# Two products with one sparse-looking dense matrix on one core: 28 chunks moved from plain fp32 matmuls to split ones, in an order written as a table

## The chip, the cores and the metric

One Trainium2 chip, one core of it. The metric is device time in microseconds (us), the median of several executions. Engines are named as in the profile: PE is TensorE's matmul and PEld its weight load, DVE is VectorE, ACT is ScalarE, POOL is GpSimd, and SP is the engine that issues most DMAs.

## The reference, cut to what matters

`adj` is a 10000 x 10000 fp32 matrix, `x` is 10000 x 128. Two layers, one after the other:

```
h  = relu(layernorm(x))
x1 = x + relu(adj @ (items @ Wi.T + bi) + h @ Wu.T + bu)
d  = rowsum(adj) ** -0.5            (0 where the row sum is 0)
h2 = relu(layernorm(x1))
out = x1 + (d * (adj @ (d * h2))) @ W.T + bl
```

So `adj` is multiplied twice, by `items` and then by `d * h2`, and its rows are summed once. The second product of a column block needs h2 of the rows with the same numbers, so it can start only when those rows of the first product are done.

## The kernel before, in words

`adj` lies transposed in memory and is cut into 20 row blocks (b) of 512 rows by 20 column blocks (k) of 512 columns; the last block in each direction is 272 wide. One (b, k) piece is a **chunk**, 128 partitions x 2048 fp32 (1 MB), and one `Step`. The first pass goes over all 400 chunks, row block after row block; its steps have `turn` 0 to 19. In it, a row block b also takes the second product of the columns k < min(b, 10), whose h2 exists already, into a PSUM bank `part_ps`, which is saved to memory at the end of the row block (L383, L387). The second pass (turn 20 to 39) loads the 255 chunks that are left again, finishes the second product and adds the saved part (L598).

There are three kinds of chunks in the first pass:

- **native** (N): PE multiplies the raw fp32 chunk by the fp32 items, 4 tiles, two matmul records each (L665). Neither ACT nor DVE has to prepare the chunk, but it stays in its raw buffer until PE is done with it.
- **single** (S): ACT rounds the chunk to the shorter fp32r type (`a_hi`, L319), DVE subtracts to get the rest (`a_lo`, L485, the "split"), and PE does three fp32r matmuls for each tile: hi x hi, hi x lo (L673, L675) and lo x hi (L682), 12 in all.
- **double** (D): like a single one, and the same split chunk is also multiplied by h2, so 24 matmuls.

The chunk k = 19 has half the tiles: 7 matmuls instead of 12. Each of the two split buffers (`SPLIT`) is free for ACT again when PE has done the matmuls with `a_hi` of the split two before (`a_hi_used`), and there are five raw buffers (`RAW`). SP loads chunk g when chunk g-5 has been released (L238 to L253): a native one by PE, a split one by DVE's split, and both by the row sums.

Every chunk of the first pass is also summed for the row sums: DVE adds three quarters of it into PSUM (`acc`, L514; L509 and L511 for the first two of a row block), and POOL adds the last quarter (`acc_plane`, L298). POOL starts a native chunk as soon as the sum of the chunk before is done, and a split chunk when its split is done. DVE folds the four at the end of a row block (L519 to L523).

Each engine runs through the list of steps in order, and does at fixed positions (`pos`, 0 to 19) of a row block what belongs to the row block before or to this one: at pos 1 ACT copies the two PSUM results (L379, L383), and at pos 2 stores the part (L387); at pos 4 PE multiplies by the weights (L703, L705); at pos 7 DVE makes x1 (L576 to L588); at pos 10 and pos 12 DVE does the layernorm statistics and their factors (L535 to L571, the Newton step at L565 to L568); at pos 13 ACT waits for those factors and applies them (L359, L366), at pos 14 it scales h2 (L391), at pos 15 it stores h2 (L402); at pos 16 PE transposes. So at pos 13 ACT stands still, with the splits of pos 14 and later behind it, until DVE has finished pos 12.

The items and h2 are used in split form as well. A **conversion** (ACT L329, DVE L472) makes it in place for one column block, a few steps ahead of its first use. An item block that is still used natively can't be converted before its last native use; the wait for it is at L465.

Which chunk is native is said by `is_native`: k = 11, 14 and 17 always (these items are never converted), and k = 1 to 9 as long as b <= k; 114 chunks. `order_of` (L42 to L70) makes the order of the kinds in a row block by a rule: a running `lead` that singles lower by 1.8 and natives and doubles raise by 1.2 and 0.9, with the double whose h2 is newest at the end.

```
row block  0  NNSSNNSNSNNSNSNNSNSN
row block  5  NDSSNNSDNSNSDNSNDSND
row block  8  NDSSDNSDNSDDSNSDNSDD
row block 10  NDSSDDSNDSDDSNDDSDSD
row blocks 11 to 19  NDSSDDSDNSDDSDNSDDSD
```

Of the kernel before, what the change touches and what calls it, by code (L numbers as in the profile page):

```python
# [15 lines left out]
STAY_NATIVE = (11, 14, 17)  # L16


def is_native(b, k):
    return k in STAY_NATIVE or (1 <= k <= 9 and b <= k)  # L20

# [19 lines left out]

def order_of(b):  # L42

    doubles = [k for k in range(NB) if k < min(b, EARLY)]
    natives = [k for k in range(NB) if is_native(b, k)]
    singles = [k for k in range(NB) if k not in doubles and k not in natives]
    tail = [doubles.pop()] if b and b <= EARLY else []
    order, lead = [], 0.0
    total = len(doubles) + len(natives) + len(singles)
    d, n, s = len(doubles), len(natives), len(singles)  # L50
    while len(order) < total:

        def due(rest, whole):
            return len(rest) / whole if rest else -1.0
        if singles and (lead >= 0 and len(order) > 1 or not order and not natives):
            order.append(singles.pop(0))
            lead -= 1.8
        elif due(doubles, d) > due(natives, n) and order:
            order.append(doubles.pop(0))
            lead += 0.9  # L60
        elif natives:
            order.append(natives.pop(0))
            lead += 1.2
        elif doubles:
            order.append(doubles.pop(0))
            lead += 0.9
        else:
            order.append(singles.pop(0))
            lead -= 1.8
    return order + tail  # L70
# [60 lines left out]
conversions = []  # L131
for k in PLAIN:
    if is_native(0, k):
        first = step_at(1, k + 1, k)
        conversions.append(Conversion(1, k, first.g - 8, first.g))
    else:
        first = step_at(1, 0, k)
        conversions.append(Conversion(1, k, max(0, first.g - 2), first.g))
# [10 lines left out]
def gnn_kernel(nc, adj, adj_last, items, xs, wi, wu, w, bi, bu, bl, out):  # L149
# [7 lines left out]
    def sb(name, shape, dt=f32):  # L157
        return nc.alloc_sbuf_tensor(name, shape, dt)
# [9 lines left out]
    acc_plane = sb("acc_plane", [128, R])  # L168
    s_t = sb("s_t", [128, R])
    x_in = sb("x_in", [128, C * F + C])  # L170
    h0_t = sb("h0_t", [128, R])
    part = sb("part", [128, R])
# [5 lines left out]
    res = sb("res", [128, C, F])  # L178

# [52 lines left out]
    with block:  # L232
# [75 lines left out]
        def _(act):  # L308
# [31 lines left out]
            def norms(turn, pos, user, tail):  # L340
# [10 lines left out]
                if pos == 13:  # L351
                    act.wait_ge(norm_ready, turn + 1)
                    if tail:
                        if n > EARLY and n < NB - 1:
                            act.wait_ge(h2_stored, 16 * (n - EARLY))
# [17 lines left out]
            def tail1(n, pos):  # L373
                cols = min(R, N - n * R)
                if pos == 1:
                    act.wait_ge(chunk_used, LAST_STEP[n].g + 1)
                    if n:
                        act.wait_ge(nat_ready, n)
                    nc.scalar.activation(s_t[:, 0:cols], s_ps[n % 2][:, 0:cols], ACT.Copy).then_inc(s_ready, 1)  # L379
                    if n:  # L380
                        if n > 1:
                            act.wait_ge(part_stored, 16 * (n - 1))
                        nc.scalar.activation(part[:, 0:cols], part_ps[:, 0:cols], ACT.Copy).then_inc(  # L383
                            part_saved, 1)
                if pos == 2 and n:
                    act.wait_ge(part_saved, n)
                    act.dma_start(part_dram[n, :, 0:cols], part[:, 0:cols]).then_inc(part_stored, 16)  # L387
# [24 lines left out]
            def load_part(b):  # L412
                cols = min(R, N - b * R)
                act.wait_ge(part_stored, 16 * (NB - 1))
                act.wait_ge(s_ready, NB + b)
                act.dma_start(part[:, 0:cols], part_dram[b, :, 0:cols]).then_inc(part_loaded, 16)
# [37 lines left out]
        def _(dve):  # L454
# [8 lines left out]
            def convert(c):  # L463
                dve.wait_ge(feat_hi_ready, c.number + 1)
                if c.p == 1 and is_native(0, c.k):  # L465
                    dve.wait_ge(chunk_used, step_at(1, c.k, c.k).g + 1)
# [324 lines left out]
```

## Time and profile before

| | us |
|---|---|
| median of 3 runs | 2307.08 (2305.97 to 2307.35) |
| the profiled execution's own time | 2308.77 |
| its span in the profile | 2307.0 |
| PE busy | 2278.5 (99%) |
| DVE busy | 2058.7 (89%) |
| ACT busy | 1149.2 (50%) |
| POOL busy | 434.3 (19%) |

1.8 us of the execution's own time lie around the span. The first pass takes the span to 1602.84 us (the copy at L379 at the start of turn 20), the rest is the second pass. The copy at L379 is at pos 1 of each row block, and its start times mark the row blocks in the windows below: row block 1 is 78.07 to 145.92 us, row block 10 is 767.82 to 859.92 us.

### The profile page before, as it was taken

The page shows a single profiled execution, that of the slowest core. Times are in us where ns is not written, and L with a number is a line of the kernel's source. Part 1 is how long each engine was busy: PE and PEld are TensorE (multiplying, and loading weights), DVE is VectorE, ACT ScalarE, POOL GpSimd, SP SyncE. Part 2 cuts the span into 40 slices and gives each one's busy share as a digit, 9 for nine tenths or more (in the row PEclk, how much of TensorE's full clock was granted, in tenths as well). Part 3 has the DMA queues.
Part 4 walks back from the last instruction along what each step waited for, and adds up shares of the span by engine and source line. Part 5 has one row for each costly group of instructions (what it writes and reads, how often), then busy time and mean ns, then how long its engine had stood idle before and what let it go on. Part 6 is the DMA issues. An engine that isn't in the chain of part 4 may idle for free.

```text
span 2307.0 us, 25911 instructions
## 1 busy us (share of the span) xinstructions
PE 2278.5 (99%) x9680; PEld 1734.6 (75%) x9680; DVE 2058.7 (89%) x1854; ACT 1149.2 (50%) x900; POOL 434.3 (19%) x348
## 2 busy tenths in 40 slices
PE   8999999999999999999999999999999999999999
PEld 4566666677777777877877877788788888888887
DVE  7988989898999888898998899898888888888888
ACT  3233343434444444344344344445766766666665
POOL 2323322222223222222222222221000000000000
PEclk9999999999999999999999999999999999999999
DMA  9988777776776766776776776767999999999998
GB/s 383 352 302 333 303 286 285 276 286 270 271 258 252 265 218 247 269 256 245 275 254 244 273 258 244 265 228 277 371 399 406 399 401 396 413 406 410 410 408 303
DMA packets 118205, 714.89 MB, mean 310 GB/s; under 512 B 13120, under 2 KB 14144, under 8 KB 38208
## 3 DMA queue, kind: packets, MB, share of 16 engines
q1 hardware_dynamic: 98928, 679.72, 77.3%
q10 hardware_dynamic: 19152, 33.53, 4.0%
q8 instruction: 76, 1.25, 0.2%
q14 instruction: 49, 0.40, 0.0%
HBM read 695.45 MB, written 17.74 MB: 309 GB/s over the span
## 4 chain that ended last, share of the span: by engine, by line
PE 83%; DVE 8%; ACT 3%; issue 3%; DMA 2%; SPq 0%; ACTq 0%; DVEq 0%
PE s_ps L682 18%; PE s_ps L673 17%; PE s_ps L675 17%; PE s_ps L665 12%; PE part_ps L675 5%; PE part_ps L673 5%; PE part_ps L682 5%; DVE a_lo L485 3%; DVE acc L514 3%; ACT a_hi L319 2%; DMA feat_f<-items 1%; DMA raw<-adj 1%; PE nat L725 1%; PE nat L705 1%; PE nat L703 1%
## 5 line engine op out<-in xcount | busy, mean ns | idle before, releaser
L319 ACT ACTIVATE a_hi<-raw 128x2048 fp32r<-128x2048 f32 (+1 forms) x541 | 1010.0, 1876 | 816.3 <-PE part_ps L675 279.5
L485 DVE TENSOR_TENSOR a_lo<-raw,a_hi 128x2048 fp32r<-128x2048 f32 (+3 forms) x541 | 1167.1, 2162 | 206.1 <-ACT a_hi L319 202.6
L673 PE MATMUL s_ps<-a_hi,feat 128*128 128x512 f32 (+1 forms) x2084 | 839.9, 404 | 9.3 <-ACT a_hi L319 9.0
L675 PE MATMUL s_ps<-a_hi,feat 128*128 128x512 f32 (+1 forms) x2084 | 801.3, 386 | 0.0
L298 POOL TENSOR_TENSOR acc_plane<-acc_plane,raw 128x512 f32<-128x512 f32 (+1 forms) x340 | 433.4, 1275 | 1164.6 <-DVE a_lo L485 1096.5
L514 DVE TENSOR_TENSOR acc<-acc,raw 128x1536 f32<-128x1536 f32 (+1 forms) x360 | 620.4, 1723 | 6.8 <-DVE acc L514 0.5
L682 PE MATMUL s_ps<-a_lo,feat 128*128 128x512 f32 (+1 forms) x2084 | 560.2, 389 | 10.9 <-DVE a_lo L485 9.9
L673 PEld LDWEIGHTS s_ps<-a_hi,feat 128*128 128x128 f32 x2084 | 392.8, 188 | 109.1 <-issue 21.2
L682 PEld LDWEIGHTS s_ps<-a_lo,feat 128*128 128x128 f32 x2084 | 379.9, 188 | 110.2 <-DVE a_lo L485 38.8
L675 PEld LDWEIGHTS s_ps<-a_hi,feat 128*128 128x128 f32 x2084 | 393.1, 189 | 91.9 <-issue 18.6
L665 PE MATMUL s_ps<-raw,feat_f 128*128 128x512 f32 (+1 forms) x912 | 405.4, 590 | 2.4 <-DMA raw<-adj 2.4
L665 PEld LDWEIGHTS s_ps<-raw,feat_f 128*128 128x128 f32 x912 | 172.5, 191 | 179.0 <-issue 169.1
L673 PE MATMUL part_ps<-a_hi,feat 128*128 128x512 f32 (+1 forms) x580 | 221.4, 384 | 0.0
L675 PE MATMUL part_ps<-a_hi,feat 128*128 128x512 f32 (+1 forms) x580 | 221.4, 384 | 0.0
L682 PE MATMUL part_ps<-a_lo,feat 128*128 128x512 f32 (+1 forms) x580 | 151.2, 383 | 0.0
L673 PEld LDWEIGHTS part_ps<-a_hi,feat 128*128 128x128 f32 x580 | 109.5, 189 | 21.3
L675 PEld LDWEIGHTS part_ps<-a_hi,feat 128*128 128x128 f32 x580 | 109.4, 189 | 21.2
L682 PEld LDWEIGHTS part_ps<-a_lo,feat 128*128 128x128 f32 x580 | 107.0, 188 | 21.2
L379 ACT ACTIVATE s_t<-s_ps 128x512 f32<-128x512 f32 (+1 forms) x20 | 11.7, 586 | 88.7 <-PE part_ps L682 81.2
L359 ACT ACTIVATE feat_f<-x1d,shift,rs 128x128 f32<-128x128 f32 x43 | 17.8, 483 | 64.1 <-DVE shift L571 64.1
L329 ACT ACTIVATE feat<-feat_f 128x512 fp32r<-128x512 f32 x37 | 22.8, 616 | 32.7 <-DMA feat_f<-items 32.7
L350 ACT ACTIVATE root<-rec 128x12 f32<-128x12 f32 (+2 forms) x21 | 4.4, 211 | 67.6 <-DVE rec L555 67.6
(67 smaller groups left out, 689.2 us busy)
## 6 DMA issues: line engine op xcount, KB each, us to landing
raw<-adj SPq DMA_DIRECT2D x624, 1024.0 KB, 6.9
raw<-adj_last SPq DMA_DIRECT2D x30, 544.0 KB, 4.4
x_and_d<-x1d ACTq DMA_DIRECT2D x20, 258.0 KB, 5.3
x_in<-x_and_d ACTq DMA_DIRECT2D x20, 258.0 KB, 10.3
feat_f<-items SPq DMA_DIRECT2D x20, 256.0 KB, 9.8
x_in<-xs ACTq DMA_DIRECT2D x20, 256.0 KB, 2.8
out<-res ACTq DMA_DIRECT2D x20, 256.0 KB, 7.6
part_of_second<-part ACTq DMA_DIRECT2D x18, 256.0 KB, 2.0
```

What stands on the lines that cost most here:

```text
L298: nc.gpsimd.tensor_tensor(plane, plane, raw[:, st.slot, 3 * n:4 * n], ALU.add).then_inc(plane_summed, 1)
L319: nc.scalar.activation(a_hi[:, st.s % SPLIT, 0:st.width], raw[:, st.slot, 0:st.width], ACT.Copy).then_inc(a_hi_ready, 1)
L329: nc.scalar.activation(feat[c.hi][:], feat_f32[c.lo][:], ACT.Copy).then_inc(feat_hi_ready, 1)
L485: nc.vector.tensor_tensor(a_lo[:, st.s % SPLIT, 0:width], raw[:, st.slot, 0:width], a_hi[:, st.s % SPLIT, 0:width].bitcast(f32), ALU.subtr ...
L514: nc.vector.tensor_tensor(here, here, planes_of(st), ALU.add).then_inc(summed, 1)
L665: last = nc.tensor.matmul(out_, feat_f32[lo][:, t], raw[:, st.slot, t * n:t * n + n], start=opens and t == 0, stop=closes and t == C - 1)
L673: nc.tensor.matmul(out_, feat[lo][:, t], high[:, t * n:t * n + n], start=opens and t == 0, stop=False)
L675: last = nc.tensor.matmul(out_, feat[hi][:, t], high[:, t * n:t * n + n], start=False, stop=False)
L682: last = nc.tensor.matmul(out_, feat[hi][:, t], low[:, t * n:t * n + n], start=False, stop=closes and not st.tail and t == C - 1)
L703: nc.tensor.matmul(nat[:, c * F:(c + 1) * F], s_t[:, c * P:(c + 1) * P], wi_sb[:], start=True, stop=False)
L705: last = nc.tensor.matmul(nat[:, c * F:(c + 1) * F], h0_t[:, c * P:(c + 1) * P], wu_sb[:], start=False, stop=True)
L725: last = nc.tensor.matmul(nat[:, c * F:(c + 1) * F], s_t[:, c * P:(c + 1) * P], w_sb[:], start=True, stop=True)
```

## The change

28 native chunks become split ones (singles): two in each of row blocks 0 to 5, 7 and 8, and one in each of row blocks 6 and 9 to 19. The items of k = 14 are now converted too, so there is one conversion more, and one more buffer for the low half. The order of the kinds in a row block is looked up in a table, with one string for each row block 0 to 10, one for 11 to 18 and one for 19. A conversion of an item is placed two steps after its last native use at the earliest, and 8 steps ahead of its first split use otherwise.

The number of natives, doubles and singles in row blocks 0 to 10 goes from 12/0/8, 12/1/7, 11/2/7, 10/3/7, 9/4/7, 8/5/7, 7/6/7, 6/7/7, 5/8/7, 4/9/7, 3/10/7 to 10/0/10, 10/1/9, 9/2/9, 8/3/9, 7/4/9, 6/5/9, 6/6/8, 4/7/9, 3/8/9, 3/9/8, 2/10/8, and in 11 to 19 from 3/10/7 to 2/10/8.

The buffer `part` goes: ACT puts the part to be stored into `res`, and the second pass loads it into `acc_plane`. The waits follow: the copy at pos 1 waits for the store of h2 (L402) in place of the store of the last part, and the write of h2 into `res` at pos 13 waits for the store of the part.

```diff
-STAY_NATIVE = (11, 14, 17)
+STAY_NATIVE = (11, 17)
+NATIVE_UNTIL = {9: 10, 8: 8, 7: 7, 6: 7, 5: 5, 4: 4, 3: 3, 2: 2}
 def is_native(b, k):
-    return k in STAY_NATIVE or (1 <= k <= 9 and b <= k)
+    return k in STAY_NATIVE or b < NATIVE_UNTIL.get(k, 0)
+ORDERS = [
+    "NSNSSSNSNSSNNNNSSNNS",
+    "NNSSNSNSNNSNNSNNSSSD",
+    "DSSSNSSNNNSNNSNNSNSD",
+    "SSNDSSSNNNSDSNNNSNSD",
+    "NSDSNSDNSNSSNSNSDNSD",
+    "NSDSDSNDSNSDNSNNSSDS",
+    "NDSSNDSNDSNSDSNSDNSD",
+    "SSDSSDNSDDNNDSNSDSSD",
+    "NDSSSSNDDDSDSDNSDSDS",
+    "NDSSDSSNDDDSNDSDSDDS",
+    "NDSSDSDDSNDDSDDSDSSD",
+    "NDSSSDSDDSNDDDSSDSDD",
+    "SSSDSSNDDDDDDDSNSDSD",
+]
 def order_of(b):
-...
+    kinds = {"D": [k for k in range(NB) if k < min(b, EARLY)],
+             "N": [k for k in range(NB) if is_native(b, k)]}
+    kinds["S"] = [k for k in range(NB) if all(k not in ks for ks in kinds.values())]
+    return [kinds[c].pop(0) for c in ORDERS[min(b, 11) if b < NB - 1 else 12]]
 for k in PLAIN:
-...
+    first = next(st for st in STEPS if st.p == 1 and st.k == k and not st.native)
+    whole = [st for st in STEPS[:first.g] if st.k == k]
+    if whole:
+        LAST_WHOLE[k] = whole[-1]
+        place = max(first.g - 8, whole[-1].g + 2)
+        conversions.append(Conversion(1, k, place, first.g))
     else:
         conversions.append(Conversion(1, k, max(0, first.g - 2), first.g))
@@ scalar, pos 13
-                        if n > EARLY and n < NB - 1:
-                            act.wait_ge(h2_stored, 16 * (n - EARLY))
+                        if EARLY <= n < NB - 1:
+                            act.wait_ge(part_stored, 16 * n)
@@ scalar, pos 1
-                        if n > 1:
-                            act.wait_ge(part_stored, 16 * (n - 1))
-                        nc.scalar.activation(part[:, 0:cols], part_ps[:, 0:cols], ACT.Copy)
+                        if EARLY < n:
+                            act.wait_ge(h2_stored, 16 * (n - EARLY))
+                        nc.scalar.activation(part_out[:, 0:cols], part_ps[:, 0:cols], ACT.Copy)
@@ vector, convert
-                if c.p == 1 and is_native(0, c.k):
-                    dve.wait_ge(chunk_used, step_at(1, c.k, c.k).g + 1)
+                if c.p == 1 and c.k in LAST_WHOLE:
+                    dve.wait_ge(chunk_used, LAST_WHOLE[c.k].g + 1)
```

## Rows read from the trace of the kernel before

**Rows 1.** The page: busy time of each engine over the span.

```profile
PE 2278.5 (99%) x9680; PEld 1734.6 (75%) x9680; DVE 2058.7 (89%) x1854; ACT 1149.2 (50%) x900; POOL 434.3 (19%) x348
```

**Rows 2.** Windows: stretch, length, busy and (instructions) by engine, PEclk, DMA share, GB/s.

```profile
23.00:78.00 55.00, 52.77 (x160) 29.42 (x160) 52.58 (x53) 17.48 (x18) 22.01 (x16) 1.00 1.02 409
...
78.07:145.92 67.85, 67.85 (x228) 40.68 (x227) 63.56 (x68) 23.39 (x26) 22.10 (x17) 1.00 0.89 336
145.92:215.70 69.78, 69.78 (x244) 43.65 (x243) 61.84 (x68) 24.40 (x27) 22.45 (x17) 1.00 0.83 313
215.70:288.62 72.92, 72.59 (x260) 46.40 (x259) 64.51 (x67) 25.86 (x28) 22.12 (x17) 1.00 0.77 296
288.62:363.33 74.71, 74.49 (x276) 49.39 (x275) 67.62 (x70) 27.79 (x29) 22.45 (x17) 1.00 0.79 291
363.33:441.42 78.09, 76.62 (x292) 52.36 (x291) 69.84 (x71) 29.59 (x30) 21.89 (x17) 1.00 0.74 283
441.42:519.25 77.83, 77.83 (x308) 55.58 (x307) 71.17 (x72) 31.62 (x31) 22.20 (x17) 1.00 0.73 277
519.25:599.95 80.70, 80.39 (x324) 58.42 (x323) 73.86 (x73) 33.56 (x32) 21.93 (x17) 1.00 0.73 277
599.95:684.02 84.07, 82.43 (x340) 61.41 (x339) 76.37 (x74) 35.62 (x34) 21.97 (x17) 1.00 0.70 259
684.02:767.82 83.80, 83.80 (x356) 64.55 (x355) 78.89 (x76) 37.53 (x34) 22.00 (x17) 1.00 0.71 264
767.82:859.92 92.10, 88.93 (x372) 69.56 (x371) 78.82 (x75) 39.44 (x35) 21.94 (x17) 0.96 0.64 232
...
859.92:1547.19 687.27, 687.26 (x2969) 539.66 (x2968) 628.68 (x585) 305.69 (x265) 176.00 (x136) 1.00 0.71 254
...
1547.19:1602.84 55.65, 52.11 (x379) 48.91 (x377) 47.77 (x74) 27.25 (x34) 13.20 (x18) 1.00 0.71 240
1602.84:1667.40 64.56, 59.52 (x261) 47.42 (x260) 56.54 (x61) 46.83 (x42) 0.00 (x0) 0.97 0.97 376
```

**Rows 3.** The chain that ended last, row block 1: four matmuls, one native chunk.

```profile
101.77 0.91 PE s_ps L682 x4
102.68 3.43 PE s_ps L665 x8
```

**Rows 4.** Timeline of DVE: three sums running; a split and its sum.

```profile
120.36 5.50 DVE L514 TENSOR_TENSOR acc<-acc,raw 128x1536 f32<-128x1536 f32 x3
...
1053.03 2.28 DVE L485 TENSOR_TENSOR a_lo<-raw,a_hi 128x2048 fp32r<-128x2048 f32 x1
1055.22 1.76 DVE L514 TENSOR_TENSOR acc<-acc,raw 128x1536 f32<-128x1536 f32 x1
```

**Rows 5.** Timeline of ACT and DVE at the start: the first conversion, first split.

```profile
12.91 0.63 ACT L329 ACTIVATE feat<-feat_f 128x512 fp32r<-128x512 f32 x1 [10.89 <-DMA feat_f<-items]
18.55 2.29 DVE L485 TENSOR_TENSOR a_lo<-raw,a_hi 128x2048 fp32r<-128x2048 f32 x1 [1.11 <-ACT a_hi L319]
```

**Rows 6.** Timeline around position 13 of row block 10, four engines.

```profile
830.22 0.80 PE L673 MATMUL s_ps<-a_hi,feat 128*128 128x512 f32 x1 [3.17 <-ACT a_hi L319]
825.18 0.49 ACT L359 ACTIVATE feat_f<-x1d,shift,rs 128x128 f32<-128x128 f32 x1 [8.52 <-DVE shift L571]
823.41 1.13 DVE L567 TENSOR_SCALAR newt<-newt 128x12 f32<-128x12 f32 x1
823.24 1.28 POOL L298 TENSOR_TENSOR acc_plane<-acc_plane,raw 128x512 f32<-128x512 f32 x1 [0.43 <-DVE acc L514]
```

**Rows 7.** Two lines of DVE by source: duration ns min/median/max.

```profile
L567 DVE TENSOR_SCALAR newt<-newt x21: 171/173/1153, 55.1 to 1644.1; 128x12 f32<-128x12 f32 x19, 128x4 f32<-128x4 f32 x1, 128x8 f32<-128x8 f32 x1
L485 DVE TENSOR_TENSOR a_lo<-raw,a_hi x541: 727/2289/2295, 18.5 to 2300.1; 128x2048 fp32r<-128x2048 f32 x157, 128x1024 fp32r<-128x1024 f32 x14, 128x1088 fp32r<-128x1088 f32 x9, 128x544 fp32r<-128x544 f32 x1
```

**Rows 8.** DMA issues: KB each, us from issue to landing.

```profile
part_of_second<-part ACTq DMA_DIRECT2D x18, 256.0 KB, 2.0
scaled_h<-res ACTq DMA_DIRECT2D x9, 256.0 KB, 6.0
```

More of the change, by code:

```diff
@@ L39, in __init__ @@
         self.second = p == 2 or k < min(b, EARLY)
-def order_of(b):
[L44 to L70, printed above, removed]
+ORDERS = [
[13 more added lines that the diff above has]
+]
+def order_of(b):
+    kinds = {"D": [k for k in range(NB) if k < min(b, EARLY)],
+             "N": [k for k in range(NB) if is_native(b, k)]}
+    kinds["S"] = [k for k in range(NB) if all(k not in ks for ks in kinds.values())]
+    return [kinds[c].pop(0) for c in ORDERS[min(b, 11) if b < NB - 1 else 12]]
 STEPS = []
@@ L131 @@
 conversions = []
+LAST_WHOLE = {}
 for k in PLAIN:
-    if is_native(0, k):
-        first = step_at(1, k + 1, k)
-        conversions.append(Conversion(1, k, first.g - 8, first.g))
+    first = next(st for st in STEPS if st.p == 1 and st.k == k and not st.native)
[3 more added lines that the diff above has]
+        place = max(first.g - 8, whole[-1].g + 2)
+        assert place < first.g, (k, first.b)
+        conversions.append(Conversion(1, k, place, first.g))
     else:
-        first = step_at(1, 0, k)
         conversions.append(Conversion(1, k, max(0, first.g - 2), first.g))
@@ L168, in gnn_kernel @@
     acc_plane = sb("acc_plane", [128, R])
+    part = acc_plane
     s_t = sb("s_t", [128, R])
@@ L171, in gnn_kernel @@
     h0_t = sb("h0_t", [128, R])
-    part = sb("part", [128, R])
     x1d = sb("x1d", [128, C * F + C])
@@ L178, in gnn_kernel @@
     res = sb("res", [128, C, F])
+    part_out = res[:].rearrange("p c f -> p (c f)")
     wi_sb, wu_sb = sb("wi_sb", [128, F]), sb("wu_sb", [128, F])
@@ L380, in tail1 @@
                     if n:
-                        if n > 1:
-                            act.wait_ge(part_stored, 16 * (n - 1))
-                        nc.scalar.activation(part[:, 0:cols], part_ps[:, 0:cols], ACT.Copy).then_inc(
+                        if EARLY < n:
+                            act.wait_ge(h2_stored, 16 * (n - EARLY))
+                        nc.scalar.activation(part_out[:, 0:cols], part_ps[:, 0:cols], ACT.Copy).then_inc(
                             part_saved, 1)
@@ L386, in tail1 @@
                     act.wait_ge(part_saved, n)
-                    act.dma_start(part_dram[n, :, 0:cols], part[:, 0:cols]).then_inc(part_stored, 16)
+                    act.dma_start(part_dram[n, :, 0:cols], part_out[:, 0:cols]).then_inc(part_stored, 16)
                 if pos == 14:
@@ L415, in load_part @@
                 act.wait_ge(s_ready, NB + b)
+                act.wait_ge(rows_summed, NB)
                 act.dma_start(part[:, 0:cols], part_dram[b, :, 0:cols]).then_inc(part_loaded, 16)
```

## The prediction

> **What bounds the kernel now.** I read the busy times first: PE is busy for 2278.5 us of a span of 2307.0, DVE for 2058.7 [rows 1]. So PE sets the time and DVE is close behind it, and the question is in which stretches they change places. The windows, one for each row block, answer that [rows 2]. In row blocks 11 to 18 (859.92 to 1547.19) PE is busy for 687.26 of 687.27 us, 85.9 us a row block, and DVE for 628.68, 78.6 a row block: DVE has 7.3 us to spare in each. In row block 1 it is busy for 63.56 of 67.85 us, and from 23 to 78 us, in row block 0, for 52.58 of 55.00, with PE at 52.77 and a DMA share of 1.02: there all three are full.
>
> The length of a row block follows a rule. A native chunk costs PE 3.43 us, and four matmuls of a split one 0.91 us, so a single chunk 12 x 0.2275 = 2.73 us and a double one 5.46 [rows 3]. From one row block to the next a native chunk and a second product are exchanged for a split chunk with one: 5.46 - 3.43 = 2.0 us more. Row blocks 1, 2, 6 and 9 lie on 67.85 + 2.0 x (b - 1) us within 0.1 (67.85, 69.78, 77.83, 83.80), but 3, 4 and 7 are 1.1, 0.9 and 0.9 above it, 5 and 8 2.2 each, and 10 is 6.3 above its 85.85 [rows 2]. All six, and none of the others, have a native chunk at pos 13.
>
> The rows around pos 13 of row block 10 show why. POOL begins to sum that native chunk at 823.24, as soon as the chunk before is summed, and just then DVE works on the layernorm factors of pos 12: an operation that takes 173 ns at the median takes 1.13 us there, up to POOL's end. ACT has waited 8.52 us for these factors, its splits of the next chunks stand behind that wait, and PE, done with the native chunk, waits for a_hi for 3.17 us [rows 6, 7]. The granted clock of that row block is 0.96 in place of 1.00 [rows 2]: some 3 us in which PE ran at 1.2 instead of 2.4 GHz, after that wait. The Trainium skill (SBUF — State Buffer, Who interferes with whom) says that a DVE operation with two SBUF inputs, or in a 2-port mode, and a GpSimd one that reads SBUF share a port pair, and that the one that comes second waits for the whole of the other. By that rule the trace agrees: 0.96 us longer.
>
> **The change, part by part.**
>
> *PE.* 28 chunks go from 3.43 to 2.73 us, 0.70 us each, and the one in row block 19, which is 272 wide, saves about half. That is 1.4 us in a row block that loses two natives, 0.7 in one that loses one, 27 x 0.7 + 0.4 = 19.3 in all. The number of second products stays.
>
> *DVE.* Each of the 28 chunks is split now: 2.20 us more, the distance from the split at 1053.03 to the sum at 1055.22 [rows 4]. It was summed before and still is. One conversion is new and several move (row block 0 has 10 in place of 8; 1 and 7 one more each; 5, 8 and 9 one fewer), at 0.6 us each, the length of the one on ACT [rows 5]; DVE's is taken alike. To DVE's measured busy time of each row block I add that, and 1.0 us for short gaps: three sums that follow each other take 5.50 us, 0.11 more for each than 1.76 [rows 4], and the linked small operations leave more. ACT takes 1.9 us for each new split; at 50% busy [rows 1] it has room except at pos 13.
>
> What each engine then needs, by row block:
>
> 1: PE 66.45, DVE 63.56 + 4.4 + 0.6 + 1.0 = 69.6. 2: 68.45, 67.2. 3: 70.45, 69.9. 4: 72.45, 73.0. 5: 74.45, 74.6. 6: 77.15, 74.4. 7: 78.45, 79.9. 8: 80.45, 81.2. 9: 83.15, 81.5. 10: 85.15, 82.0. 11 to 18: 85.2, 81.8 each.
>
> So up to row block 8, except in 6, the two engines are level, where DVE had 4 to 8 us to spare. Two engines that hand work to each other through two buffers don't both run full. The trace has this from two sides. Where DVE has 5 us or more to spare and no native chunk stands at pos 13, a row block is 0 us over PE's need (row blocks 2, 6, 9). The first row block of the second pass, in which both are nearly full, has 64.56 us for 59.52 of PE: 5.0 over. From 23 to 78 us, with the DMA full too, it is 2.2 over [rows 2]. The nearest of these to a level row block is the last, with the DMA as a third load that row blocks 3 to 8 don't have (0.70 to 0.79). I take 1.5 us over the larger need in a level row block, and 0.6 where 1.6 us or more are left (6, 9, 10); the ends 0 and 5.0 are kept for the range.
>
> Row blocks 1 to 3: what DVE needs together, 206.7, is more than PE's 205.35 (row block 1 starts with DVE late from row block 0, so I add them up); with 4.5 on it 211.2, against 210.55 now: +0.65.
> Row blocks 4 to 10: 74.5 + 76.1 + 77.75 + 81.4 + 82.7 + 83.75 + 85.75 = 561.95 against 571.30: -9.35. This has the waits at pos 13 in it: in the new table only row blocks 0 and 3 have a native chunk at pos 13, so those of 4, 5, 7, 8 and 10 go, and what is late there next is DVE itself.
> Row blocks 11 to 18: 3.4 us are left to DVE, and the three doubles at pos 11 to 13 cover ACT's 4.5 us of pos 13 and 14 with 5.46 us of PE each. Eight times 0.7: -5.6. The bounds are this and +4, from row block 19, where DVE is at 47.77, PE at 52.11, and 3.5 us are lost [rows 2]: 0.5 for each.
>
> *Row block 0.* Two splits and two conversions more, 4.4 + 1.2 = 5.6 us for DVE, which is full from 23 us on. Against that, a single chunk stands at pos 1 now. The first split of before starts at 18.55; the first conversion starts at 12.91 [rows 5], and with 0.6 and 1.9 us on ACT behind it the new first split can start at 15.4: 3.1 us earlier. +2.5. The bounds are -1.4, if PE or the DMA set the end, and +5.6, if the early start brings nothing: the split at pos 1 comes ahead of the first sum, which releases the raw buffers of chunks 0 and 1, and SP's sixth load is queued behind that.
>
> *Row block 19:* one native fewer, -0.4; three singles at its start can add a wait or the row of doubles take one away, so within 2 us either way. The first row block of the second pass and all behind it issue the same work.
>
> *The shared buffer.* At pos 1 ACT now waits for a store of h2 that was issued at pos 15. Six chunks, at least 16 us, lie between, and it lands in 6.0 us. At pos 13 ACT waits for the part stored at pos 2, which lands in 2.0 us [rows 8]. With the store slower than 16 us, the copy of the part, and PE's next double chunk behind it, would be late. In the second pass the part is loaded into the buffer of the row sums, whose last use was a row block earlier. Nothing for either.
>
> Sum: 2.5 + 0.65 - 9.35 - 5.6 - 0.4 = -12.2 us. The profiled execution, 2308.77, would become 2296.6; it lies 1.7 above the median of 2307.08, so the median becomes 2295.
>
> **The rivals.**
>
> *DVE keeps up everywhere.* The table is written for each row block, and could place natives and doubles so that PE never waits. Then every row block is at PE's need: -1.4, 205.35 - 210.55 = -5.2, 551.25 - 571.30 = -20.05, -5.6 and -0.4, together -32.65: 2274. For it: row blocks 2, 6 and 9 are exactly there now. Against it: there DVE had more than 5 us to spare, and row blocks 4, 7 and 8 are over PE's need by count alone. Chance 0.21.
>
> *The gains are eaten up.* Over by 3.2 us instead of 1.5 in the seven level row blocks (1 to 5, 7, 8) adds 12, and nothing is left: 2307. Chance 0.14.
>
> *DVE becomes the bound, and the kernel is slower.* If the level row blocks lose what the first row block of the second pass loses, 5.0 us, the sum is 7 x 3.5 = 24.5 higher: 2319. It decides from 3.3 us a row block on. For it: that row block is the only one in the trace in which both are full without natives between, and row block 0 adds a late DVE to it. Against it: in its 64.56 us PE ran part of the time at half clock (0.97) and ten conversions fall there. Chance 0.10.
>
> *The splits meet POOL.* If the added splits were held by POOL's sums of 1.28 us [rows 6], 28 x 1.28 = 36 us of DVE would come on top, in row blocks that have none to spare: about 2320. The longest of 541 splits took 2.295 us with a median of 2.289 [rows 7], so none was held, because POOL starts together with DVE's sum, which has one input in PSUM. The rule of the Trainium skill named above has this collision for two SBUF inputs; here the order of the waits keeps the two apart. Chance 0.03.
>
> **How the numbers follow.** The forecast of 2295 has 0.52. A measurement of this kernel tells some 0.2% (4.6 us) from no change. Faster is the forecast and the first rival, 0.73; the same is 0.14; slower the last two, 0.13. The range goes from 2275, just inside the first rival, to 2308, a little above the case without a gain: it leaves out the two slower cases and the outer part of these two, 2 in 10 together. The forecast alone has 0.6 to 2.5 us over in the level row blocks (-6.3 and +7) and half of the ends of row blocks 0 and 11 to 18 (-2 and +3.5): 2287 to 2305.
>
> **What the changed profile would show.** Row blocks 11 to 18 at 85.2 us each, PE without a wait; DVE at 80.8. Row blocks 4 to 10 about 562 us together, DVE busy for 97% or more in 4, 5, 7 and 8, and PE's waits there spread over many chunks and named after a_lo, not one long wait at pos 13; the 1.1 us operation at L567 only in row block 3. Row block 0 ends 1 to 4 us later and 1 to 3 take as long as before. Splits at 2.29 us. I am wrong if row blocks 1 to 8 follow PE's need (then it is the first rival), if they are longer than before, or if PE waits in 11 to 18.

## The result

The changed kernel takes 2275.61 us (median of 4, 2274.62 to 2277.71) against 2306.69 for the kernel before on the same chip: 31.1 us less, a ratio of 0.9866 with a 95% interval of 0.9854 to 0.9877. The forecast was 2295, a gain of 12; the first rival, that DVE keeps up everywhere, had 2274. The profiled execution took 2275.62 us, with a span of 2273.8.

The busy times of the changed kernel, from its page (to be read against [rows 1]):

```profile
PE 2251.2 (99%) x9792; PEld 1752.9 (77%) x9792; DVE 2108.7 (93%) x1883; ACT 1204.4 (53%) x929; POOL 435.1 (19%) x348
```

The windows of the changed kernel by row block, with the columns of [rows 2]: length, then busy time of PE, PEld, DVE, ACT, POOL. The first two lines below are row block 0 from 23 us on and row block 1; 836.78 to 1517.57 is row blocks 11 to 18.

```profile
23.00:79.02 56.02, 52.26 (x167) 30.41 (x167) 55.32 (x54) 20.82 (x20) 21.74 (x16) 1.00 1.00 395
79.02:145.67 66.65, 66.56 (x235) 41.63 (x233) 64.52 (x69) 29.25 (x29) 22.10 (x17) 1.00 0.89 337
145.67:215.57 69.90, 68.73 (x253) 45.40 (x254) 68.64 (x72) 27.93 (x30) 22.19 (x17) 1.00 0.84 314
215.57:285.87 70.30, 70.30 (x268) 48.05 (x267) 68.67 (x71) 28.01 (x30) 22.51 (x17) 1.00 0.85 310
285.87:358.27 72.40, 72.40 (x284) 51.05 (x283) 70.94 (x72) 31.76 (x31) 22.53 (x17) 1.00 0.80 301
358.27:432.65 74.38, 74.38 (x300) 54.04 (x299) 71.45 (x71) 33.39 (x32) 21.93 (x17) 1.00 0.76 293
432.65:509.82 77.17, 77.17 (x313) 56.31 (x312) 75.59 (x74) 35.40 (x33) 22.29 (x17) 1.00 0.75 284
509.82:588.17 78.35, 78.35 (x332) 59.98 (x331) 75.93 (x75) 36.25 (x36) 21.99 (x17) 1.00 0.74 278
588.17:668.57 80.40, 80.40 (x348) 62.99 (x347) 78.03 (x74) 38.93 (x35) 22.01 (x17) 1.00 0.73 269
668.57:751.66 83.09, 83.09 (x360) 65.25 (x359) 80.78 (x77) 39.05 (x34) 22.04 (x17) 1.00 0.76 270
751.66:836.78 85.12, 85.12 (x376) 68.23 (x375) 80.10 (x75) 41.53 (x37) 22.03 (x17) 1.00 0.69 251
836.78:1517.57 680.79, 680.79 (x3002) 545.85 (x3001) 646.13 (x595) 323.26 (x273) 176.17 (x136) 1.00 0.72 257
1517.57:1568.57 51.00, 50.75 (x383) 48.98 (x381) 47.98 (x74) 27.36 (x35) 13.23 (x18) 1.00 0.75 254
```

The prediction's needs of PE were 66.45, 68.45, 70.45, 72.45, 74.45, 77.15, 78.45, 80.45, 83.15, 85.15 and 85.2 us. The lengths are 66.65, 69.90, 70.30, 72.40, 74.38, 77.17, 78.35, 80.40, 83.09, 85.12 and 85.10: all on it within 0.2 us, except row block 2. DVE is busy for up to 98% of a row block, and in row blocks 1 to 18 PE doesn't wait for it; its one wait there, in row block 2, is for ACT.

Against [rows 2] the 33.2 us of the span are: row block 0, 0.95 longer (79.02 to 78.07); 1 to 3, 206.85 to 210.55, -3.7; 4 to 10, 550.91 to 571.30, -20.4; 11 to 18, -6.5; 19, 51.00 to 55.65, -4.65; the second pass, 705.2 to 704.2, +1.0.

At pos 12 and 13 of row block 10, which had cost PE 3.17 us [rows 6], the changed kernel's timeline of ACT and DVE, and then of POOL, shows this:

```profile
806.69 0.49 ACT L359 ACTIVATE feat_f<-x1d,shift,rs 128x128 f32<-128x128 f32 x1 [1.75 <-DVE shift L572]
...
803.81 1.76 DVE L515 TENSOR_TENSOR acc<-acc,raw 128x1536 f32<-128x1536 f32 x1
...
805.88 0.17 DVE L568 TENSOR_SCALAR newt<-newt 128x12 f32<-128x12 f32 x1
...
803.97 1.31 POOL L298 TENSOR_TENSOR acc_plane<-acc_plane,raw 128x512 f32<-128x512 f32 x1 [3.17 <-DVE a_lo L486]
808.93 1.31 POOL L298 TENSOR_TENSOR acc_plane<-acc_plane,raw 128x512 f32<-128x512 f32 x1 [3.66 <-DVE a_lo L486]
```

POOL adds beside DVE's sum at 803.81 and not again before 808.93, so the operation of pos 12 takes 0.17 us where it took 1.13, and ACT stands still for 1.75 us where it stood for 8.52. The granted clock is 1.00 in that row block, 2.4 GHz throughout, where it was 0.96.

### The profile page after: what moved, and what is told of

Same layout as the page of the kernel before. It is cut to its first block, busy times and chain, and to the rows that moved or that the text cites. A ratio compares the mean times of both kernels' runs of the same rounds, so it can differ in the third digit from the quotient of the medians.

```text
span 2273.8 us, 26252 instructions
## 1 busy us (share of the span) xinstructions
PE 2251.2 (99%) x9792; PEld 1752.9 (77%) x9792; DVE 2108.7 (93%) x1883; ACT 1204.4 (53%) x929; POOL 435.1 (19%) x348
## 3 DMA queue, kind: packets, MB, share of 16 engines
q8 instruction: 77, 1.26, 0.2%
## 4 chain that ended last, share of the span: by engine, by line
PE 92%; DVE 4%; DMA 2%; ACT 1%; issue 1%; SPq 0%; ACTq 0%; DVEq 0%
PE s_ps L683 20%; PE s_ps L674 20%; PE s_ps L676 20%; PE s_ps L666 12%; PE part_ps L676 6%; PE part_ps L674 6%; PE part_ps L683 6%; DVE a_lo L486 2%; ACT a_hi L319 1%; DVE acc L515 1%; DMA raw<-adj 1%; PE nat L726 1%; PE nat L706 1%; PE nat L704 1%; PE h_ps L696 1%
## 5 line engine op out<-in xcount | busy, mean ns | idle before, releaser
L319 ACT ACTIVATE a_hi<-raw 128x2048 fp32r<-128x2048 f32 (+1 forms) x569 | 1065.0, 1878 | 787.1 <-PE s_ps L676 335.3
L486 DVE TENSOR_TENSOR a_lo<-raw,a_hi 128x2048 fp32r<-128x2048 f32 (+2 forms) x569 | 1228.6, 2164 | 129.4 <-ACT a_hi L319 123.9
L674 PE MATMUL s_ps<-a_hi,feat 128*128 128x512 f32 (+1 forms) x2196 | 875.2, 400 | 8.0 <-ACT a_hi L319 6.6
L676 PE MATMUL s_ps<-a_hi,feat 128*128 128x512 f32 (+1 forms) x2196 | 843.5, 385 | 0.0
L683 PE MATMUL s_ps<-a_lo,feat 128*128 128x512 f32 (+1 forms) x2196 | 588.2, 388 | 8.7 <-DVE a_lo L486 8.0
L674 PEld LDWEIGHTS s_ps<-a_hi,feat 128*128 128x128 f32 x2196 | 413.4, 188 | 104.5 <-issue 19.9
L683 PEld LDWEIGHTS s_ps<-a_lo,feat 128*128 128x128 f32 x2196 | 401.7, 188 | 108.5 <-DVE a_lo L486 31.6
L676 PEld LDWEIGHTS s_ps<-a_hi,feat 128*128 128x128 f32 x2196 | 413.7, 188 | 92.7 <-issue 14.1
L666 PE MATMUL s_ps<-raw,feat_f 128*128 128x512 f32 (+1 forms) x688 | 304.1, 589 | 0.0
L666 PEld LDWEIGHTS s_ps<-raw,feat_f 128*128 128x128 f32 x688 | 129.7, 190 | 135.5 <-issue 128.1
L379 ACT ACTIVATE s_t<-s_ps 128x512 f32<-128x512 f32 (+1 forms) x20 | 11.7, 584 | 61.1 <-PE part_ps L683 50.7
```

Of the source, the lines that this page charges most:

```text
L319: nc.scalar.activation(a_hi[:, st.s % SPLIT, 0:st.width], raw[:, st.slot, 0:st.width], ACT.Copy).then_inc(a_hi_ready, 1)
L486: nc.vector.tensor_tensor(a_lo[:, st.s % SPLIT, 0:width], raw[:, st.slot, 0:width], a_hi[:, st.s % SPLIT, 0:width].bitcast(f32), ALU.subtr ...
L666: last = nc.tensor.matmul(out_, feat_f32[lo][:, t], raw[:, st.slot, t * n:t * n + n], start=opens and t == 0, stop=closes and t == C - 1)
L674: nc.tensor.matmul(out_, feat[lo][:, t], high[:, t * n:t * n + n], start=opens and t == 0, stop=False)
L676: last = nc.tensor.matmul(out_, feat[hi][:, t], high[:, t * n:t * n + n], start=False, stop=False)
L683: last = nc.tensor.matmul(out_, feat[hi][:, t], low[:, t * n:t * n + n], start=False, stop=closes and not st.tail and t == C - 1)
```

## The experiments

Theory A: what a row block loses over PE's need is decided by where the kinds stand, not by how much room DVE has in all. The rival is the prediction's step: two level engines lose some 1.5 us in each row block.

**The order alone.** The natives of before, with two neighbours exchanged:

```
     return order + tail      ->
     order = order + tail
     if b in (3, 4, 5, 7, 8, 10):
         order[13], order[14] = order[14], order[13]
     return order
```

> The kernel before with all its natives; only the kinds at pos 13 and 14 change places in row blocks 3, 4, 5, 7, 8 and 10, so that no native chunk stands at pos 13 from row block 1 on. Theory A, that the native chunk at pos 13 is what these six row blocks lose (1.1, 0.9, 2.2, 0.9, 2.2, 6.3 us over PE's need): 13.6 us less than before, near 2293, and row blocks at 71.9, 73.9, 75.9, 79.9, 81.9 and 85.9 us. Rival, that they lose it to something else (DVE's load, the DMA), and the wait only moves: within 3 us of before, one long wait of PE in row block 10 still there at another position.

Measured: 2294.79 us (2294.41 to 2295.01), ratio 0.9950 (0.9935 to 0.9965): 11.9 us less. Its windows of row blocks 5, 8 and 10 and of the first that it didn't touch, 11:

```profile
360.79:436.62 75.83, 75.83 (x292) 52.57 (x291) 68.83 (x71) 29.73 (x31) 21.88 (x17) 1.00 0.77 288
...
594.26:676.07 81.81, 81.81 (x340) 61.54 (x339) 75.57 (x74) 35.74 (x34) 21.98 (x17) 1.00 0.71 265
...
759.87:845.71 85.84, 85.84 (x372) 67.51 (x371) 77.84 (x75) 39.46 (x35) 22.00 (x17) 1.00 0.68 247
845.71:931.56 85.85, 85.85 (x372) 67.43 (x371) 78.59 (x74) 38.31 (x34) 22.01 (x17) 1.00 0.71 258
```

75.83, 81.81 and 85.84 are PE's need, 67.85 + 2.0 x (b - 1), to 0.05 us; they were 78.09, 84.07 and 92.10. The six row blocks together are 13.7 us shorter in the traces, 13.6 were expected; the medians differ by less, mainly because the execution traced of the kernel before, 2308.77 us, lay 1.7 above its median. Theory A holds for these row blocks.

**How much of it is POOL.** The kernel before, with POOL's sum at pos 13 held back:

```
     pool.wait_ge(summed, st.g)
+    if st.pos == 13:
+        pool.wait_ge(norm_ready, st.turn + 1)
```

> The kernel before, with POOL's sum of a native chunk at pos 13 held until DVE has made the layernorm factors of pos 12, so that the two can't meet. The operation at L567 then takes 0.17 us in all row blocks. If the meeting with POOL is what the six row blocks lose, all 12 us of the swap at pos 13 and 14 come back: 2295. If it is only one part beside ACT's stand at pos 13, at most 0.98 us of each of six comes back, and in row block 10 perhaps the clock too: 2 to 8 us, 2299 to 2305, with PE's long wait in row block 10 shorter but there.

Measured: 2301.00 us (2299.11 to 2302.06), ratio 0.9973 (0.9962 to 0.9984): 5.6 us less, in the middle of the second case. The trace is of the fastest execution, 2299.11, so its windows show more than the medians: 8.6 us less in the six row blocks. Row blocks 3, 4 and 7 are at PE's need (71.95, 73.83, 79.81), so POOL was all they lost, the 0.9 to 1.1 us for which it held the small operation up. Row blocks 5, 8 and 10 are 76.88, 83.10 and 88.38: 1.0, 1.3 and 2.5 are left, and the waits of PE in 8 and 10 (0.46 and 2.22 us) are for ACT, which still stands for 7.56 us at pos 13 of row block 10 while PE has only the 3.43 us of a native to go on. PE's wait in row block 10 is there, a microsecond shorter, and the granted clock is 1.00 in this execution. Of the 3.7 us that the row block is shorter, 2.8 are busy time of PE (86.16 and 88.93), which ran partly at the half clock before:

```profile
823.73 0.50 PE L675 MATMUL s_ps<-a_hi,feat 128*128 128x512 f32 x1 [2.22 <-ACT a_hi L321]
...
762.28:850.66 88.38, 86.16 (x372) 67.42 (x371) 77.72 (x75) 39.45 (x35) 22.02 (x17) 1.00 0.67 241
```

**The number of natives alone.** The changed kernel's 86 natives, ordered by the rule of before (`order_of` of before in place of the table):

> The changed kernel with its 86 natives, but the order of each row block made by the rule of the kernel before. Theory A, that the number of natives gives its 19 us by itself and that level engines lose nothing where the kinds are well placed: slower than the changed kernel only by single long waits of some row blocks, 3 to 10 us, so 2279 to 2286, and most row blocks at PE's need. Rival, the step of the prediction, that level engines lose about 1.5 us in every row block unless each row block's order is chosen: 2290 to 2296, with many short waits of PE in row blocks 1 to 8.

Measured: 2308.81 us, ratio 1.0011 (1.0002 to 1.0021). Neither: the 19 us of the 28 chunks are gone altogether. Row blocks 3 and 4 of its windows, and PE's waits at the end of row block 4:

```profile
216.11:289.84 73.73, 71.28 (x268) 47.82 (x267) 69.23 (x70) 29.71 (x30) 22.22 (x17) 1.00 0.82 299
289.84:366.92 77.08, 73.60 (x284) 50.73 (x283) 71.75 (x72) 31.52 (x32) 22.22 (x17) 1.00 0.75 282
...
356.83 1.21 PE L689 MATMUL s_ps<-a_lo,feat 128*128 128x512 f32 x4 [0.94 <-DVE a_lo L492]
360.46 0.73 PE L689 MATMUL s_ps<-a_lo,feat 128*128 128x512 f32 x2 [1.49 <-DVE a_lo L492]
```

DVE has as much to do there as in the changed kernel (71.75 and 70.94 us in row block 4), and PE is 4.7 us over its need instead of 0. The rule leaves three singles side by side at pos 16 to 18, each worth 2.73 us to PE and 3.87 to DVE (2.20 from the split to the sum and 1.67 from there to the next split), and puts a native at pos 13 in row blocks 3, 4, 6, 7 and 9, where the small operation of pos 12 takes 1.13 to 1.15 us again. In 11 to 18, where its order has neither, it takes 85.47 us, close to the table's 85.10. Row block 19 has the table's kinds in the rule's order, in which at most two doubles stand side by side and not seven, and takes 57.13 us at a clock of 0.97, against the table's 51.00.

**Natives put back at pos 13.** The changed kernel with the kinds at pos 13 and 14 exchanged in row blocks 4 to 8:

> The changed kernel with the kinds at pos 13 and 14 exchanged in row blocks 4, 5, 6, 7 and 8, so that a native chunk stands at pos 13 there. Theory A, the native chunk at pos 13 costs by itself: 0.9 to 2.2 us in each of the five, 5 to 10 us in all (2281 to 2286), and DVE's operation at L568 takes 1.1 us in those row blocks. Rival, it costs only together with the splits that follow it: here another native or a double follows within two chunks, so under 2 us in all, though L568 still takes 1.1 us.

Measured: 2291.59 us, 16.0 more than the changed kernel, more than either had. The natives' place is enough to lose half of the gain. Row blocks 4 to 8 take 75.82, 75.48, 81.26, 81.49 and 84.89 us: 3.4, 1.1, 4.1, 3.1 and 4.5 more, the least where DVE had most room (2.9 us in 5; 1.5 in 4 and 1.6 in 6, 2.4 in 7 and 8). The rival isn't borne out: a double follows at once in row block 8, which loses the most. Row block 5 is also the only one in which another native follows behind one split, so its 1.1 us can't be put down to DVE's room alone. The operation at L571 (L568 before the edit) takes 1.13 to 1.15 us in 4, 5, 7 and 8. In row block 6 it takes 0.17, but POOL's addition meets the operation two lines before it, at L569, which takes 1.26 us there. 6 and 8 have a granted clock of 0.98, with waits of PE of 2.17 and 2.84 us. The 0.9 to 2.2 us that I took for each are from row blocks in which DVE has 5 us of room or more.

**Doing a split twice.** The changed kernel, with DVE's split repeated once or twice in each of row blocks 1 to 18, at the first split at pos 5 or later, or (third) at pos 1 or later:

```
+    again = EXTRA if st.p == 1 and 1 <= st.b <= NB - 2 and st.s == EXTRA_AT[st.b] else 0
+    for _ in range(again):
+        link(nc.vector.tensor_tensor(a_lo[...], raw[...], a_hi[...], ALU.subtract))
```

> The changed kernel with one split on DVE done twice in each of row blocks 1 to 18 (the first at pos 5 or later): 2.3 us more for DVE, nothing for the others. DVE has 1.3 to 2.9 us to spare in row blocks 1 to 9 by its busy time, 5.0 in 10 and 4.3 in 11 to 18. Theory A, that level engines lose nothing as long as the order is right: only what goes beyond PE's need, about 3 us in 2, 3, 4 and 6 together, so 2279. Rival, that under 1.5 us of room cost 1.5 us: every row block from 1 to 9 is longer by 1 to 2.5, so 2287 to 2295; 11 to 18 unchanged in both.

> The same with that split done three times, 4.5 us more for DVE in each of row blocks 1 to 18. Row blocks 1 to 9 go beyond PE's need by 1.6 to 3.2 us each, about 22 us in all, whatever the theory. Row blocks 10 to 18 become level: theory A has 0 to 0.3 us in each (2298), the rival 1.5 in each (2310).

> The changed kernel with one split of each of row blocks 1 to 18 done twice on DVE again, but the first one at pos 1 or later in place of pos 5. In row blocks 11 to 18 this is the double at pos 1, behind which DVE waits 2.1 us for ACT now; the one at pos 5 stood at the head of 43 us in which DVE never waits, and cost 1.45 us a row block. Theory, that room counts only where it lies: row blocks 11 to 18 are longer by 0 to 0.6 us. Rival, that DVE's total load counts: 1.4 us each again, the whole near 2301.

Measured: 2300.98 and 2344.48 us at pos 5, 2290.22 at the earlier place. The first two are beyond both expectations: one repeat costs 25 us, and 1.45 us in each of row blocks 11 to 18 (86.55), although DVE had 4.3 us to spare there by its busy time; two cost 69, 3.8 us in each (88.87). Total room is thus not what counts, and my form of theory A was wrong in this: it set the room of the whole row block against the work added at one place. The third run puts the same work at pos 1, and row blocks 12 to 18 are as long as in the changed kernel; row block 11 is 1.3 us longer, with a wait for a_lo of 0.85. The other 13 us of the third run are lost in row blocks 1 to 10, where the repeat at its new place costs about as much as at pos 5: the theory is shown for the order of 11 to 18 alone. Row block 13 in the windows of the two runs with one repeat, at pos 5 and then at pos 1:

```profile
1023.30:1109.83 86.53, 85.69 (x376) 68.02 (x375) 82.70 (x76) 40.37 (x34) 21.98 (x17) 1.00 0.71 255
```

```profile
1021.51:1106.62 85.11, 85.11 (x376) 68.23 (x375) 82.75 (x76) 40.38 (x34) 22.02 (x17) 1.00 0.73 260
```

The same 82.7 us of DVE, once with PE waiting and once without. The reason is in the timeline of DVE in row block 13 of the changed kernel:

```profile
1016.05 2.29 DVE L486 TENSOR_TENSOR a_lo<-raw,a_hi 128x2048 fp32r<-128x2048 f32 x1 [2.06 <-ACT a_hi L319]
...
1020.58 2.29 DVE L486 TENSOR_TENSOR a_lo<-raw,a_hi 128x2048 fp32r<-128x2048 f32 x1 [0.57 <-ACT a_hi L319]
...
1065.53 2.29 DVE L486 TENSOR_TENSOR a_lo<-raw,a_hi 128x2048 fp32r<-128x2048 f32 x1 [1.20 <-ACT a_hi L319]
```

All of DVE's waits for a_hi lie at 1016, 1020.6 and 1065.5. From 1020.6 to 1064 it never waits for another engine, and PE doesn't wait for it either: the table has used that stretch up. Ahead of 1016 there are 2.06 us in which work can be put. In the first two waits ACT itself waits for PE to free a split buffer (4.24 us ahead of its copy at 1014.10, 2.61 ahead of 1018.62), so DVE can't run ahead over these gaps; ahead of the third ACT is busy with its work of pos 13.

**One native chunk fewer still.** k = 17 is converted too, so row blocks 10 to 19 have one native; DVE is at 82.7 of PE's 84.4 us there. First with the table as it is but for N to S at the place of the second native; then with orders of their own for 10 to 19, and for 8 to 19 with k = 17 split from row block 9 on. Row blocks 11 to 18 of the two:

```
NDSSSDSDDSSDDDSSDSDD      (the table, N to S at pos 10)
DSSSDSDDDSNDSDDSSDSD      (an order of its own)
```

> The changed kernel with column block 17 converted as well, so that row blocks 10 to 19 have one native chunk (k = 11) in place of two; the native at pos 10 of 10 to 18 becomes a single. DVE then needs 80.8 + 2.2 + 0.5 = 83.5 us of PE's 84.4 in row blocks 11 to 18. Theory A, level engines lose nothing: 9.5 x 0.70 = 6.7 us less than the changed kernel, 2269. Rival, level row blocks lose 1.5 us: 10 x 0.8 = 8 us more than theory A has, so 2277.

> The kernel with column block 17 converted too (one native chunk in row blocks 10 to 19), with other orders in row blocks 10 to 19 only: of the singles ahead of pos 11 one goes behind it, and doubles stand at pos 10, and 12 and 13. The kinds and their numbers are those of the version that was 13 us slower than the changed kernel. If what counts is where in the row block DVE falls behind, not how much room it has in all (1.8 us a row block by the same count), all of that goes and the 9.5 chunks are gained: row blocks 11 to 18 at 84.4 us, 2269 in all, against 2275.6. If a row block needs more room than that whatever its order: 86 us each and 2282 or more.

> The same one row block further: k = 17 is split from row block 9 on, with new orders for row blocks 8 to 19. 2268 if the order decides (0.7 us less than the version that starts at row block 10); DVE then has 1.7 us of room in row block 9. Over 2275 if these orders, which leave no reserve ahead of pos 11, lose their waits back.

(The second order has its middle doubles at pos 11, 13 and 14; its expectation gives other places.)

Measured: 2288.63, 2286.49 and 2283.28 us, against 2275.6 for the changed kernel. That looked like the rival: all three lose 1.5 to 2.0 us in each such row block (86.45, 85.9, 85.9). But the waits of PE in row block 11 or 12 are of two kinds, in the first run and in the second:

```profile
888.20 1.20 PE L683 MATMUL s_ps<-a_lo,feat 128*128 128x512 f32 x4 [1.09 <-DVE a_lo L486]
```

```profile
927.78 0.47 PE L674 MATMUL s_ps<-a_hi,feat 128*128 128x512 f32 x1 [1.26 <-ACT s_t L379]
```

The first stands 49 us into its row block, at the double of pos 11: DVE is late near the end of its stretch without a gap (852.9 to 898.7 us). In the second DVE is never late; a double stands at pos 0, and PE waits until ACT has copied the last part out of `part_ps` (L379, then L383). In the program this wait, for `part_saved`, stands ahead of the whole first double, its product with the items included. So the new orders had removed the one wait and made another. The changed kernel has this one too, in row block 2, its only one with a double first, which is where it is 1.45 us over PE's need (ACT's two copies and then PE):

```profile
145.67 0.58 ACT L379 ACTIVATE s_t<-s_ps 128x512 f32<-128x512 f32 x1
146.15 0.59 ACT L383 ACTIVATE res<-part_ps 128x512 f32<-128x512 f32 x1
...
146.84 0.47 PE L674 MATMUL s_ps<-a_hi,feat 128*128 128x512 f32 x1 [1.26 <-ACT s_t L379]
```

The profile names L379, but it is the end of L383, at 146.74, that PE starts behind. The eight hi matmuls with the items, 1.8 us by the rule of 0.2275 each, don't touch `part_ps`; with the wait put behind them a double at pos 0 might cost nothing. No run had that.

**No double at pos 0.** The kinds at pos 0 and 1 exchanged, in that version and in the changed kernel, and then new orders under all the rules found (row blocks 11 to 18: `SSDSSDDDSDDDDSDSSSND`):

> The version with k = 17 converted and orders of its own (2286.5, row blocks 11 to 18 at 85.9 us) with the kinds at pos 0 and 1 exchanged in row blocks 2 and 10 to 18, so that no double stands at pos 0. Its trace has one wait of PE of 1.26 us in each of these row blocks, on the copies at pos 1: the first double of a row block waits until ACT has copied the part of the row block before out of PSUM. Theory, that this wait is all they lose: 1.5 us less in each of ten, 84.4 us in 11 to 18, 2272 in all. Rival, that DVE, at 82.7 us, has to lose something there whatever the order: 85 us or more, a wait for a_lo at another place, 2280.

> The changed kernel with the kinds at pos 0 and 1 exchanged in row block 2 alone, its only row block with a double at pos 0. It is 69.9 us long and should be 68.5: 1.4 us less, 2274.2, or 0.7 less if DVE, with 68.6 us busy, becomes late at pos 0 instead.

> k = 17 split from row block 9 on, new orders for row blocks 2 and 8 to 19 under three rules that the runs so far gave: no double at pos 0, no native at pos 13 with a split behind it, and DVE's longest run without a gap no longer than PE's work beside it. 10.2 chunks of 0.7 us less than the changed kernel and 1.4 us in row block 2: 2267. If DVE at 98% can't be kept without loss: 2275 or more.

Measured: 2274.28, 2275.97 and 2274.69 us. The first is 12.2 less than the version it came from, where 14.5 were expected; row block 2, which gained nothing (70.34), is 1.9 of the difference. Row blocks 12 to 18 take 84.65 to 85.0 us in it and 84.40 to 84.59 in the third, beside 82.5 of DVE. One of them:

```profile
1260.51:1344.94 84.43, 84.43 (x381) 68.93 (x380) 82.53 (x76) 42.26 (x36) 22.07 (x17) 1.00 0.72 262
```

So a row block can be at PE's need with DVE 98% busy; it is a matter of order. The second is a miss: row block 2 stays at 70.38, because DVE is late at pos 0 instead, with a wait of 1.68 us. The third was expected at 2267 and is a miss in total: it loses 2.53 us at one a_lo in row block 2, though its order was made by the three rules, and the first row block of the second pass takes 67.75 us instead of 64.75.

> The version before with two orders put back that its windows show as losses: row block 2 as in the changed kernel (row blocks 2 and 3 took 142.0 us together in place of 140.2, with a wait of 2.5 us for a_lo), and row block 19 ending on a double as in the changed kernel (51.3 and then 67.75 us in the first row block of the second pass, against 51.0 and 64.4). Row blocks 11 to 18 stay at 84.45 us. 1.8 + 3 us less than 2274.7: 2270, 5 us or 0.25% less than the changed kernel. Rival, that the first row block of the second pass varies by itself (64.4 to 67.8 in the runs so far) whatever row block 19 ends on: 2273.

Measured: 2270.20 us (2269.99 to 2270.48, 5 runs), ratio to the kernel before 0.9844 (0.9831 to 0.9858). Beside the changed kernel's 0.9866 (0.9854 to 0.9877) the two intervals just overlap; no run of the one (up to 2270.48) reaches the other's (from 2274.62), and the medians are 5.4 us apart, as expected. Row blocks 2 and 3 are back at 69.88 and 70.29, which is the 1.8 us expected of them. The first row block of the second pass takes 66.0 us, 1.75 less where 3 were expected; whether the end of row block 19 decides it stays open.

**The buffer alone.** The kernel before with `part = acc_plane`, the part stored from `res`, the two exchanged waits, and one more that the diff above leaves out: the load of the part waits for the last row sums:

> The kernel before with nothing but the shared buffer and its waits (the part stored from res, loaded into acc_plane). The prediction has nothing for it: 2306.7 within 1 us, all row blocks as before. If the exchanged waits at pos 1 or pos 13 held ACT, row blocks 11 to 18 would be longer than 85.9 us.

Measured: 2306.49 us, ratio 0.9997 (0.9988 to 1.0007): nothing, as expected. Row blocks 11 to 18 are at 85.9 us. Row block 10 is 90.93 us at a granted clock of 0.98, against 92.10 at 0.96, behind the same wait of PE (3.16 and 3.17 us), so that part of its length isn't the same in each execution.

## Why the prediction was wrong

The first bound, PE, and its needs were right: 28 chunks at 0.7 us, row by row. In row blocks 11 to 18 the saving was 0.81 us each in place of 0.70, 6.5 in place of 5.6. The cause seen in the trace of before, the native chunk at pos 13 with POOL's collision and ACT's stand, was right too: the exchange of two neighbours takes the whole of it away, 11.9 us by the medians, and holding POOL back 5.6. One reading in it was short: the granted clock of 0.96 over 92.1 us is about 7 us at 1.2 GHz and not some 3, and what that cost is about 3 us. The buffer was nothing, as said. Row block 0 was 0.95 us longer where +2.5 was taken: the first split started at 13.82 us, 4.7 earlier and not 3.1, and 5.6 - 4.7 is 0.9.

**The step that failed** is the one that read "I take 1.5 us over the larger need in a level row block, and 0.6 where 1.6 us or more are left". It measured 0 (within 0.2) in nine of ten row blocks, and the 1.45 us of the tenth, row block 2, are a wait for ACT's copy and not for DVE. The step was 7 x 1.5 + 3 x 0.6 = 12.3 of the 21.0 us between the 12.2 forecast and the 33.2 measured. The others are DVE's need counted above PE's, 4.25, row block 19, 4.25, row block 0, 1.55, and row blocks 11 to 18, 0.9, less 1.2 that row blocks 1 to 10 do lie over PE's need and 1.05 of the second pass.

It was wrong in kind, not in size: between the same two totals, 82.7 us of DVE and PE's own work, the loss was 0 or 1.4 us by the place of one split, and at 82.5 beside 84.4 it was 0, 1.5 or 2.0 us by the order. The rows I took it from don't show it. The first row block of the second pass, which I called nearly full in both, has DVE busy for 56.54 of 64.56 us, 88%, and consists of singles alone; from 23 to 78 us the DMA is full. The nearest row was row block 1 of before: DVE busy for 63.56 of 67.85 us, 94%, and 0 over PE's need. The prediction left it out, and set row blocks 2, 6 and 9 aside for their 5 us of room.

A second term was mis-sized: DVE's need. For row blocks 4, 7 and 8 it said 73.0, 79.9 and 81.2 us; the windows have 70.94, 75.93 and 78.03. Of the 2 to 4 us, 1.0 was the allowance for gaps, and 1.0 the collision at pos 12, which the busy times of row blocks 4, 7 and 8 contained and which I had just said would go. In row block 7 most of the rest is the edge of the window, which lies where PE ends a row block: by the part of each split that is inside, it holds 1.24 splits more than before and not 2. About 1 us in row block 8 stays unexplained. DVE's busy time rose by 50.0 us in all, not by 61.6 and the conversions; 3.9 of the difference is the operation of pos 12, and most of the rest would be overlap, since an instruction is shown 0.08 us or so longer than the distance to the next [rows 4].

A third was mis-sized too: row block 19. It lost 3.5 us before, and its new order has 0.3 of PE idle in 51.0 us. I had -0.4 for it, and noted that the row of doubles might take a wait away, within 2 us; it was 4.65 for the row block.

The rival that came true was given 0.21 on the ground that row blocks 4, 7 and 8 were over PE's need by count. They weren't, by the second term. The sign that I had named for it, that row blocks 1 to 8 follow PE's need, came. That its 2274 lies within 2 us of the measured time is partly luck: it took row block 0 2.4 us too short, row blocks 1 to 3 1.5 and the second pass 1.0, and row block 19 4.25 us too long. What the prediction got right in its rivals: nothing in the traces speaks for splits held by POOL; the longest is 2.296 us in the changed kernel.

What stays open: how much a native at pos 13 costs at a given room of DVE. With 5 us or more it was 0.9 to 2.2 us, and 6.3 in row block 10 with the half clock; with 2.9 us it was 1.1, and with 1.5 to 2.4 us 3.1 to 4.5. Half-clock stretches are part of it in row blocks 6 and 8, but not in 4 and 7. Row block 19 with the same kinds in the rule's order took 57.13 us, so its 4.65 us are the order's; that it is the run of doubles in it is only argued.

## What to carry to other kernels

Where one engine feeds another through two buffers, compare their work over each stretch between the feeder's gaps, not over the whole. In row blocks 11 to 18, work put ahead of a gap cost nothing, and the same work at the head of the stretch without a gap cost 1.45 us although 4.3 us were free in all. Both engines can run at 98 and 100% if no stretch is over. As a rule for making orders it wasn't complete: the order made by it for row block 2 still lost 2.5 us. When an order is changed, read what the freed time runs into: here a wait for DVE made way for a wait for ACT's copy, with nearly the same total, and only the name behind the wait told them apart. A cheaper kind of work pays only together with an order that keeps its feeder ahead: the 28 chunks in the old rule's order gave nothing, the exchange of two neighbours in six row blocks 12 us, and the 28 chunks in an order of their own 31.

## What the runs showed that was not expected

A wait of PE costs more than the profile shows as its length. With the split repeated at pos 5, the two waits in row block 13 are 0.50 and 0.34 us, and the row block is 1.45 longer; PE's busy time grew from 85.1 to 85.7 us as well. The rows around the first wait say why:

```profile
1071.25 0.39 PE L682 MATMUL part_ps<-a_hi,feat 128*128 128x512 f32 x1
1071.48 0.39 PE L684 MATMUL part_ps<-a_hi,feat 128*128 128x512 f32 x1
1072.37 1.20 PE L691 MATMUL s_ps<-a_lo,feat 128*128 128x512 f32 x4 [0.50 <-DVE a_lo L494]
```

Matmuls start 0.23 us apart and are shown 0.39 long, so the next was due at 1071.71, 0.66 before it started, and the four behind the wait take 1.20 us where four elsewhere take 1.07.

A DVE operation on at most 128 x 12 elements took 1.12 to 1.15 us instead of 0.17 in the row blocks with a native chunk at pos 13, where POOL's addition starts beside it: 3, 4, 5, 7, 8 and 10 before, 0 and 3 in the changed kernel. Holding POOL back made all 21 of them 0.17 us. By these times this is the lock of the shared port pair that the Trainium skill describes (SBUF — State Buffer, Who interferes with whom), in a place where 1 us of a tiny operation stood ahead of ACT's work of a row block. In row block 10 the held operation ends with POOL's, at 824.5 us [rows 6]. It has one input in SBUF, and no run shows whether it ran in a 2-port mode.
